# Order of the first loads in an attention layer: second chunk of x ahead of Wq and Wk, Wo behind the stacks

**Trace summary.** The page is one execution under the profiler, slowest core; times in us unless marked ns, Lnnn a source line. Parts: engine busy times, 40 slices in busy tenths (PEclk is TensorE's granted clock), DMA queues, the critical chain, the costliest instruction groups (busy, mean ns, idle before and its releaser), DMA issues.

```text
span 109.5 us, 2342 instructions; the slowest of 8 cores (105.8 to 109.5 us)
## 1 busy us (share of the span) xinstructions
PE 98.1 (90%) x803; PEld 71.6 (65%) x803; DVE 83.1 (76%) x221; ACT 74.7 (68%) x182; POOL 30.5 (28%) x35
## 2 busy tenths in 40 slices
PE   5899993999999999399999999999999999999820
PEld 2255562899988888243999646779973748688600
DVE  0237992896999999609999956799999998677461
ACT  4211286589999989847499975799996875765000
POOL 2000434089200005802429100320000002997220
PEclk9999999679999999999999999999999999999998
DMA  2979699915885889940034880000000600000522
GB/s 56 160 199 304 219 200 221 187 39 135 209 208 72 249 331 216 214 103 0 0 76 111 208 186 0 0 0 9 0 0 0 182 18 0 0 6 0 191 96 96
DMA packets 9082, 12.33 MB, mean 113 GB/s; under 512 B 1072, under 2 KB 4656, under 8 KB 9072
## 3 DMA queue, kind: packets, MB, share of 16 engines
q1 hardware_dynamic: 8928, 12.06, 43.5%
q10 hardware_dynamic: 144, 0.13, 0.4%
HBM read 5.24 MB, written 1.05 MB: 57 GB/s over the span
## 4 chain that ended last, share of the span: by engine, by line
PE 52%; DVE 25%; DMA 9%; issue 6%; SPq 2%; POOLq 1%; POOL 1%; ACT 1%; DVEq 0%
PE tr_ps L315 17%; DVE probs L739 11%; PE sc_ps L306 9%; PE av_ps L368 8%; DVE probs_t L754 7%; DMA xt_in<-in_x_t 5%; PE work_ps L346 5%; DMA stacks<-qk_parts 4%; PE work_ps L359 3%; PE work_ps L418 3%; PE av_ps L395 2%; DVE qk_parts L764 2%; SPq L241 1%; DVE v_sb L805 1%; DVE row_min L739 1%
## 5 line engine op out<-in xcount | busy, mean ns | idle before, releaser
L629 ACT ACTIVATE probs<-probs,row_min 128x512 f32<-128x512 f32 x64 | 46.1, 724 | 8.6 <-DVE row_min L739 8.6
L739 DVE CUSTOM_DVE_ANT_0 probs<-sc_ps,mask 128x512 f32<-128x512 f32 x64 | 43.4, 687 | 10.3 <-PE sc_ps L306 9.1
L315 PE MATMUL tr_ps<-ident,probs 128*128 128x128 f32 x256 | 39.8, 278 | 0.7 <-DVE probs_t L754 0.3
L315 PEld LDWEIGHTS tr_ps<-ident,probs 128*128 128x128 f32 x256 | 31.8, 143 | 7.7 <-DVE probs_t L754 1.9
L306 PE MATMUL sc_ps<-stacks 96*128 96x512 f32 x60 | 27.7, 461 | 1.9 <-DMA stacks<-qk_parts 1.9
L639 ACT COPY probs_t<-tr_ps 128x512 f32<-128x512 f32 x33 | 19.1, 578 | 6.8 <-PE tr_ps L315 6.3
L754 DVE COPY probs_t<-tr_ps 128x512 f32<-128x512 f32 x31 | 21.3, 686 | 0.5 <-PE tr_ps L315 0.5
L306 PEld LDWEIGHTS sc_ps<-stacks 96*128 96x128 f32 x60 | 11.5, 191 | 8.1 <-issue 6.9
L969 POOL TENSOR_SCALAR mask<-adj_in 128x512 bf16<-128x512 int32 x4 | 7.7, 1926 | 23.0 <-DMA adj_in<-in_adj 14.2
L629 ACT ACTIVATION_READ_ACCUMULATOR probs<-probs,row_min 128x1 f32 x64 | 12.4, 193 | 0.0
L368 PE MATMUL av_ps<-probs_t,v_sb 128*32 128x512 f32 x96 | 11.5, 595 | 0.0
(11 more groups left out here) (114 smaller groups left out, 129.1 us busy)
## 6 DMA issues: line engine op xcount, KB each, us to landing
stacks<-qk_parts SPq DMA_DIRECT2D x45, 128.0 KB, 2.6
xt_in<-in_x_t SPq DMA_DIRECT2D x4, 256.0 KB, 4.0
adj_in<-in_adj SPq DMA_DIRECT2D x4, 256.0 KB, 8.6
x_res<-in_x SPq DMA_DIRECT2D x2, 512.0 KB, 5.1
adj_in<-in_adj SPq DMA_DIRECT2D x1, 1024.0 KB, 9.5
out<-w_in SPq DMA_DIRECT2D x1, 512.0 KB, 3.4
out<-adj_in SPq DMA_DIRECT2D x3, 128.0 KB, 1.9
w_in<-in_L_gnn_Wq SPq DMA_DIRECT2D x2, 128.0 KB, 5.3
```

What stands on the lines that cost most here:

```text
L315: last = pe.transpose(tr_ps[:, s % 2, cols(m)], probs[:, s % SLOTS, cols(m)], ident[:])
L629: act.activation(probs[:, s % SLOTS, :], probs[:, s % SLOTS, :], ACT.Exp, bias=row_min[:, s:s + 1], scale=-1.0, accum_out=den[:, g, HG * t ...
L739: dve.tensor_tensor_reduce(probs[:, s % SLOTS, :], sc_ps[:, bank(b, s), :], mask[:, t, :], 1.0, 3.0e38, ALU.add, ALU.min, row_min[:, s:s + ...
```

**Starting point.**

| | us |
|---|---|
| time, median of 3 runs | 110.35 (109.99 to 111.09) |
| profiled execution, its own time | 111.63 |
| span of its slowest core (core 1) | 109.5 |
| spans of its eight cores | 105.8 to 109.5 |
| busy on the slowest core: PE, DVE, ACT, POOL | 98.1, 83.1, 74.7, 30.5 |

**Computes.**

```python
def _L0_gnn_ref(x, adj, Wq, Wk, Wv, Wo):      # x (16, 512, 256), adj (16, 512, 512), W* (256, 256)
    q = heads(x @ Wq); k = heads(x @ Wk); v = heads(x @ Wv)      # 8 heads of 32
    scores = jnp.einsum('bhnd,bhmd->bhnm', q, k) / sqrt_dk
    scores = jnp.where(mask, scores, -jnp.inf)                   # mask from adj
    attn = jax.nn.softmax(scores, axis=-1)
    out = jnp.einsum('bhnm,bhmd->bhnd', attn, v)
    out = out.transpose(0, 2, 1, 3).reshape(b, n, d)
    return jax.nn.relu(out) @ Wo
x = _layernorm(x + _L0_gnn_ref(x, adj, Wq, Wk, Wv, Wo), axis=-1)
```

**Patch.** SyncE asks for both chunks of the first graph's x before any weight. Wq's and Wk's first halves follow, then the first tile of the adjacency, and only then Wq's second half. Wo is asked for behind the stacks of the second group. ScalarE casts both chunks of x (VectorE cast the second before), VectorE does the low part of each chunk in a new order around the weights, and TensorE has two fillers in the projections where it had five.

```diff
             load_x(0, 0)
+            load_x(0, 1)
             load_w("q0", wq)
             load_w("k0", wk)
-            load_x(0, 1)
+            load_adj0(0)
             load_w("q1", wq)
-            load_adj0(0)
             load_w("k1", wk)
             load_adj0(1)
             load_adj0(2)
             load_adj0(3)
+
             load_w("v", wv)
-            load_w("o", wo)
-
             stack(0, 0, range(1, HG))
             sp.wait_ge(s_xlo, DT)
             load_x(1, 0)
             load_x(1, 1)
             stack(0, 1)
+            load_w("o", wo)
             sp.dma_start(x_res[:], x_d[0]).then_inc(s_xres, 16)
...
             project_qk_first(0, 0, work_ps[:, 1, :], (0,))
-            keep_busy(2)
+            keep_busy(1)
             project_qk_first(1, 0, work_ps[:, 0, :], (0,))
-            keep_busy(3)
+            keep_busy(1)
             project_qk_first(0, 0, work_ps[:, 1, :], (1,))
...
             high_x(0)
+            high_x(1)
             act.wait_ge(s_w["k0"], 16)
...
             dve.memset(warm[:], 0.0).then_inc(s_warm, 1)
+            low_x(0)
             split_w("q0")
-            low_x(0)
+            low_x(1)
             split_w("k0", high=False)
-            dve.wait_ge(s_x[1], 16)
-            dve.tensor_copy(xt_hi[:, 0, 1, :], xt_in[:, 1, :]).then_inc(s_xhi, 1)
-            low_x(1)
             split_w("q1")
```

**Forecast.** DVE and PE, nearly full from the first masked scores, were taken to pass most of a start's shift to the end. Slowest core +0.5 - 1.1 = -0.6 us, taken as -0.3 with the other cores: 110.0 us, range 108.5 to 111.6.

**After the run.** The kernel now needs 1.4% more time.

The changed kernel took 112.36 us (median of 4, 111.87 to 112.94) against 110.62 us before (median of 4 as well): ratio 1.0144, 95% interval 1.0084 to 1.0203, so slower by 1.6 us by the ratio and 1.7 us between the medians. The forecast was 110.0 us in a range of 108.5 to 111.6, faster than before; the measured time lies outside it, on the slower side. Each ratio leaves out slow executions, in which half of the cores ran longer at a lower granted clock or which lay over 1.5% above the kernel's fastest, so it can differ from the quotient of two medians.

A forecast was written before the change was run, and what follows sets the result against it.

The forecast's parts named there:

- The last of the opening's first loads lands near 8 us as before, and the start gets about 0.4 us worse: Opening: Wk's first half, now last, lands near 8 us; more matmuls behind it, less a shorter low part, cost about 0.4 us.
- Wq's second half comes later, behind the adjacency's tile, and VectorE splits it ahead of Q's copies: Opening: Wq's second half waits behind 256 KB of adjacency and is split before Q's copies; counted within the opening's 0.5 us.
- The opening comes 0.5 us later: Sum for the opening, from the first loads and Wq's later second half: 0.5 us later.
- Wo behind the stacks gives back 1.1 us, because the stacks land earlier: Wait for the stacks: Wo no longer holds the queue ahead, so they land about 1.1 us earlier; cores not waiting gain nothing.
- The rival that was named: Opening: TensorE idles over a microsecond for Wq, its clock falls, 1.5 us or more lost; 111.6 us, chance 0.26.

**Why the prediction was wrong.**

The main cause: with the second chunk of x loaded first, Wq's first half lands 1.8 us later (cast at 6.06 instead of 4.28 us, mean of eight cores). TensorE, whose warm-up ends at 4.8 us, has no work until 6.5, and in the projections behind that idle time its matmuls start 0.43 us apart instead of 0.23, for 3 to 4 us on every core. The warm-up's own matmuls are 0.43 us apart in both kernels. Before, where at most 0.5 us of idle time followed, the slow pace was over by 7.5 us on every core, ahead of the matmuls on the second chunk of x; with the change it lasted until 9.6 to 12.2 us. Doubling the warm-up matmuls from 8 to 16 in the changed kernel, which fills just this hole, took the time from 112.4 to 109.7 us, a ratio of 0.989 to the kernel before; the same doubling in the kernel before, which has hardly a hole, gave 1.001. With only the second chunk of x moved, the kernel before took 112.0 us (1.014), as much as with the whole change.

- **The last of the opening's first loads lands near 8 us as before, and the start gets about 0.4 us worse.** Wrong, in size and in kind, and this is the step that failed. The first halves of Wq and Wk were both cast by 7.4 us on every core (means 6.06 and 6.84), so the last of the four loads came earlier than before (the second chunk of x at 8.14 on the slowest core). The sum looked only at the last landing and not at the first: TensorE's wait for Wq, of 1.0 to 2.35 us, and its slow matmuls behind it stood in the sum at nothing.
- **Wq's second half comes later, behind the adjacency's tile, and VectorE splits it ahead of Q's copies.** Wrong as a cost. It was split at 8.92 us in the mean, against 9.23 before, and Q's first copy waited for TensorE on every core (0.2 to 2.4 us, 1.66 on the slowest), not for it. With the adjacency's tile behind it again it came about 1 us earlier; those times, 110.4 to 113.8 us, are too spread to say whether that is worth something.
- **The opening comes 0.5 us later.** Mis-sized: the first masked score came 1.6 us later in the mean (12.62 to 14.25). The pace, not the late start, makes most of it: with 16 warm-up matmuls the projections start as late as in the changed kernel (6.60 and 6.50 us), but the first masked score comes at 12.92. So, as an estimate from one profiled execution of each kernel, about 0.3 us of the 1.6 is the late start and 1.3 us the slow matmuls.
- **Wo behind the stacks gives back 1.1 us, because the stacks land earlier.** Right in size, not shown in mechanism. Wo late alone made the kernel before 1.1 us faster (ratio 0.990), and putting Wo back ahead of the stacks in the changed kernel made it 1.4 us slower (113.8 us). But only one core of the kernel before, the slowest, had a TensorE that waited for the stacks (1.9 us); neither the changed kernel nor that with Wo put back shows such a wait. And the fifth masked score, the first that needs stacks, came no earlier with Wo late in the profiled executions: 17.86 us against 17.66 in the kernel before, and 19.49 against 18.87 in the changed one (means of eight cores). That the size came out at 1.1 us may be luck.
- **The rival that was named** (TensorE stands idle for over a microsecond, its clock falls behind that, 111.6 us) is in the main what happened. It had the idle time and the slow matmuls right, and was given a quarter of the chance, though its own landing time of Wq, near 6 us, lies behind the end of the warm-up. It put the time 0.8 us too low. It expected little from the stacks, where Wo's place measured 1.1 us. And a fall is seen on three cores only (1, 3 and 4), whose projections began at 0.23 us and went to 0.43 some 2 us later; on the other five no matmul runs at 0.23 before 9.6 us.

On core 3 of the changed kernel the granted clock is 0.50 from 9 to 11 us, where the matmuls are 0.43 us apart, so the slow pace is that of TensorE's lower clock, 1.2 GHz, and the fast one that of 2.4 GHz. The Trainium skill, on its page "TensorE: Matmul & The Clock Gate" (section "Part 1: The HAM clock gate"), says that the array runs at 1.2 GHz by default and that activity releases it to 2.4 GHz, and gives 426.7 and 215.7 ns from one 512-column matmul to the next at the two. The traces here agree on the slow one, 0.43 us, and show 0.23 us for the fast one; with 16 warm-up matmuls the pace goes from 0.43 to 0.23 us within the warm-up. The row of the granted clock is a poor witness of it: on core 2 of the changed kernel it reads 1.00 from 7.1 to 10.4 us while the matmuls are 0.43 us apart. On core 3 it does fall, to five tenths in the profile's slice from 8 to 11 us and to eight, seven, five and five tenths in those from 11 to 22 us.

What stays open: whether the other parts of the change (fewer fillers, the adjacency's tile ahead of Wq's second half) add to the opening's cost. The second chunk of x first makes 1.4% alone and all but Wo's part makes 2.6%, with intervals that overlap; putting back the fillers (112.5 us) brought nothing, and putting back the adjacency's place (110.4 to 113.8 us) decides nothing. Whatever they add is no longer seen with the longer warm-up, whose ratio of 0.989 is that of Wo late alone (0.990).

**What to carry to other kernels.**

When loads are put in another order, write down when each engine gets its first work, not only when the last load lands: here the last landing moved earlier and the kernel became slower, because TensorE's first operand moved later and its matmuls behind the wait ran at little more than half the pace. If TensorE has to wait at the start, make the warm-up reach as far as the first operand: 8 more warm-up matmuls were worth 2.7 us with the hole and nothing without. Read TensorE's speed from the spacing of equal matmuls as well as from the granted clock.

**What the runs showed that was not expected.**

Between the fifth masked score and the end every core takes 89.0 to 90.6 us in both kernels, whatever happened before; in the eight other runs only two cores take longer (91.2 and 91.3 us, with 16 warm-up matmuls). Behind that point a shift of the opening is not made up.

The slow pace behind the hole differs from core to core in one execution. In the changed kernel core 3 begins at 0.23 us between matmuls and goes to 0.43 only from 9.0 us on, while core 2 begins at 0.43 and reaches 0.23 at 10.75. The spacing of 0.43 us comes back on core 3 between 18 and 22 us, with a granted clock of 0.58 there:

```profile
13.00:19.00 6.00, 5.96 (x20) 4.08 (x20) 5.43 (x14) 3.27 (x8) 1.28 (x1) 0.71 0.51 120
19.00:23.00 4.00, 4.00 (x14) 3.15 (x14) 1.78 (x4) 2.11 (x5) 0.00 (x0) 0.58 0.85 132
```

(The columns are the stretch and its length, busy time of PE, its weight loads, DVE, ACT and POOL with their instructions, granted clock, DMA share and GB/s.) That core is the slowest of the eight, and the kernel's time is its time. Such a second slow stretch, at matmuls 0.43 us apart between 17 and 22 us, stands on five cores of the changed kernel (0, 2, 3, 5 and 6, spans 109.2 to 110.9 us) and not on the other three (107.1 to 107.7). In the kernel before three cores have one between 13 and 23 us (0, 1 and 6, spans 107.3 to 109.5; on core 1 it follows the wait for the stacks), the others end at 105.8 to 107.1. So the slowest cores are among those with such a stretch, with and without the change; whether the change makes it more frequent can't be said from one execution of each.
